# Cross-attention in a decoder layer: value products two steps behind the scores, the last head group's chunks in reverse, and a smaller lead of the max pass

### Which function is being tuned?

```python
q = (query @ Wq.T).reshape(B, Sq, H, dk).transpose(0, 2, 1, 3)     # Sq 2048, H 16, dk 16
k = (key @ Wk.T).reshape(B, Sk, H, dk).transpose(0, 2, 1, 3)       # Sk 1601
v = (value @ Wv.T).reshape(B, Sk, H, dk).transpose(0, 2, 1, 3)
scores = jnp.einsum('bhqd,bhkd->bhqk', q, k) / jnp.sqrt(jnp.float32(dk))
causal = jnp.tril(jnp.ones((Sq, Sk), dtype=bool))
scores = jnp.where(causal[None, None], scores, jnp.float32(-1000000000.0))
p = jax.nn.softmax(scores, axis=-1)
x = jnp.einsum('bhqk,bhkd->bhqd', p, v)
x = x.transpose(0, 2, 1, 3).reshape(B, Sq, D)
return x @ Wo.T
```

### What was edited?

Value products of a step are issued after the scores of the second step behind it, not the next one (`BEHIND`), and the copies of the sums and the `out` entries move back by the same one step. The last head group takes its chunks in the order 3, 2, 1, 0. The lead of the max pass at the start is 0.045 of its work and no longer 0.08. The weight halves that GpSimd splits follow the order of the chunks.

```diff
-CHUNKS = [(g, c) for g in range(NG) for c in range(NC)]
+CHUNKS = [(g, c if g < NG - 1 else NC - 1 - c) for g in range(NG) for c in range(NC)]
...
-START, RAMP = 0.08, 0.5
+START, RAMP = 0.045, 0.5
+BEHIND = 2
...
-    for step in range(-1, NSTEP + 2):
+    for step in range(-1, NSTEP + BEHIND + 1):
...
-            if place == 2 and step - 2 in LAST_OF:
-                entries.append(("out", STEPS[step - 2][0]))
+            if place == 2 and step - BEHIND - 1 in LAST_OF:
+                entries.append(("out", STEPS[step - BEHIND - 1][0]))
...
-                for n in range(NSTEP + 2):
+                for n in range(NSTEP + BEHIND + 1):
...
-                    if 1 <= n <= NSTEP:
-                        values(n - 1)
+                    if BEHIND <= n < NSTEP + BEHIND:
+                        values(n - BEHIND)
...
-                    if n - 1 in LAST_OF:
-                        copy_sums(rho - 1)
+                    if n - BEHIND in LAST_OF:
+                        copy_sums(LAST_OF.index(n - BEHIND))
```

### Where does the old version spend its time?

The page is one execution under the profiler, slowest core; times in us unless marked ns, Lnnn a source line. Parts: engine busy times, 40 slices in busy tenths (PEclk is TensorE's granted clock), DMA queues, the critical chain, the costliest instruction groups (busy, mean ns, idle before and its releaser), DMA issues. The chain is left out here.

```text
span 1214.0 us, 23047 instructions
## 1 busy us (share of the span) xinstructions
PE 1110.5 (91%) x8522; PEld 700.4 (58%) x8542; DVE 789.8 (65%) x1570; ACT 504.2 (42%) x664; POOL 257.9 (21%) x192
## 2 busy tenths in 40 slices
PE   3789999998859999999999999988999999999992
PEld 1557776776522333334333333268988888888981
DVE  5666666665859988888888887037645444444454
ACT  2344554554311466666666666833112111211220
POOL 3200000001400344244052334014640000000046
PEclk9899999999975999999999999987999999999996
DMA  6050000000295708635573420113951111111124
GB/s 202 1 200 1 0 0 0 0 0 27 92 174 115 132 2 278 80 87 186 127 131 106 174 70 2 70 70 142 424 190 53 43 52 43 52 43 52 35 83 143
DMA packets 59519, 111.73 MB, mean 92 GB/s; under 512 B 6014, under 2 KB 47935, under 8 KB 55999
## 3 DMA queue, kind: packets, MB, share of 16 engines
q1 hardware_dynamic: 56382, 102.46, 29.2%
q0 software_dynamic: 3072, 8.39, 2.1%
HBM read 66.40 MB, written 44.43 MB: 91 GB/s over the span
## 5 line engine op out<-in xcount | busy, mean ns | idle before, releaser
L859 DVE TENSOR_REDUCE mx_part<-p_ring 128x1 f32<-128x512 f32 (+4 forms) x640 | 333.8, 576 | 51.4 <-PE p_ring L762 32.6
L817 ACT ACTIVATE pw<-p_st 128x1024 f32<-128x1024 f32 (+4 forms) x296 | 258.1, 919 | 167.5 <-PE p_st L733 166.6
L762 PE MATMUL p_ring<-ks,qs 96*128 96x512 bf16 (+4 forms) x640 | 202.0, 357 | 21.1 <-DMA qs<-q_parts 12.9
L762 PEld LDWEIGHTS p_ring<-ks,qs 96*128 96x128 bf16 x640 | 59.1, 98 | 189.7 <-DVE mx_part L859 138.5
L733 PE MATMUL p_st<-qs,ks 98*128 98x512 bf16 (+4 forms) x592 | 159.2, 356 | 1.8 <-ACT pw L817 1.1
L1447 ACT ACTIVATE h<-p_h 128x1024 f32<-128x1024 f32 x52 | 53.2, 1023 | 231.0 <-PE p_h L1061 231.0
L750 PE MATMUL p_acc<-pw,vg 128*32 128x512 f32 (+4 forms) x1184 | 142.9, 555 | 2.5 <-POOL pw L845 2.0
L1061 PE MATMUL p_h<-xT,w_sb 128*128 128x256 bf16 x1104 | 124.6, 273 | 1.4 <-DVE xT L1459 0.4
L1074 PE MATMUL p_y<-w_sb,xhl 128*128 x1104 | 124.3, 273 | 0.0
L1061 PEld LDWEIGHTS p_h<-xT,w_sb 128*128 x1104 | 107.1, 98 | 16.6 <-issue 4.0
L1074 PEld LDWEIGHTS p_y<-w_sb,xhl 128*128 128x128 bf16 x1104 | 107.0, 98 | 12.0
(11 more groups left out here) (159 smaller groups left out, 1322.9 us busy)
## 6 DMA issues: line engine op xcount, KB each, us to landing
w_img<-w_shared SPq DMA_DIRECT2D x18, 1024.0 KB, 5.1
w_sb<-w_img SPq DMA_DIRECT2D x8, 2048.0 KB, 19.8
xhl<-in_L_ffn_routed_up SPq DMA_DIRECT2D x8, 1024.0 KB, 7.7
xhl<-in_L_ffn_routed_down SPq DMA_DIRECT2D x8, 1024.0 KB, 8.8
xb<-x_slots SPq DMA_DIRECT2D x26, 256.0 KB, 2.7
x_slots<-zeros SPq DMA_DIRECT2D x23, 256.0 KB, 3.3
y_slots<-ysb SPq DMA_DIRECT2D x23, 256.0 KB, 2.2
ks<-k_parts SPq DMA_DIRECT2D x24, 208.0 KB, 7.7
```

Of the source, the lines that this page charges most:

```text
L762: last = pe.matmul(bank[:, 0:w], qs[0:STACK, g % 2, h * T + i * P:h * T + (i + 1) * P], ks[0:STACK, g % 2, h * KT + k0:h * KT + k0 + w], s ...
L817: a.activation(pw[0:keys[j], n % PRING, 2 * pair:2 * pair + 2, off:CH], p_st[0:keys[j], pair, :, off:CH], ACT.Exp, scale=1.0 / 4.0).then_i ...
L859: v.reduce_max(mx_part[:, h * TPC + i % TPC, k0 // CH:k0 // CH + 1], bank[:, 0:w], AX_X).then_inc(s_taken, 1)
```

### How long did it take before?

| what | value |
|---|---|
| median of three runs | 1216.06 us (1214.12 to 1218.0) |
| the profiled execution, its own time | 1215.73 us |
| its span in the trace | 1214.0 us |
| TensorE matmuls busy | 1110.5 us (91%) |
| VectorE busy | 789.8 us (65%) |
| ScalarE busy | 504.2 us (42%) |
| GpSimd busy | 257.9 us (21%) |
| reductions of the max pass, VectorE, 640 | 333.8 us |
| exponentials, ScalarE, 296 | 258.1 us |

### What was expected?

It took cross-attention as bound by VectorE's max pass first, TensorE in the middle and ScalarE's exponentials near the end; -2 - 2 + 1.0 + 0.6 - 0.8 = -3.2 us gave 1213 us, range 1205 to 1220.

### Faster or slower?

The kernel now needs 1.6% more time.

The changed kernel takes 1236.33 us (median, 1231.06 to 1237.83) and the kernel before 1216.03 us: a ratio of 1.0159 with a 95% interval of 1.0123 to 1.0195. It is slower by about 20 us, outside the predicted range and on the side that had the smallest chance.

The account below looks back on a forecast made before the run.

Parts of the forecast that it names:

- the side that had the smallest chance: Whole kernel: slower by over 0.3%, chance 0.18, against 0.43 for faster and 0.39 for within 0.3%.
- The step that failed is the one on the start: Start of cross-attention: 12 us of VectorE's reductions leave the lead, most come straight back, VectorE stays the limit: -2 us.
- Values later, -2 us at most: Middle of cross-attention: values one step later find masked weights ready, saving at most the 2.0 us TensorE's matmuls waited.
- The reversed group, +0.8 us by the end alone: End of cross-attention: more short steps +1.0 us, one more copy of sums +0.6, narrower last value products -0.8.
- The other side that was named: Short diagonal steps at the end: 24 exponentials each wait 0.33 us for scores, adding 8 us, giving 1221 us.

### Why was the prediction wrong?

The main cause: the smaller start of the lead of the max pass, 0.045 of its work and not 0.08. With it alone the kernel before took 1235.35 us and not 1215.07; with 0.08 put back the changed kernel took 1215.71 us. The max pass then runs in bursts at its deadlines, with VectorE idle in between: from the first reduction to the fourth chunk of the first group VectorE stood idle for 29.3 us, before the change for 9.9 us, while the durations of its 177 reductions there add up to 100.7 and 100.5 us.

**The step that failed is the one on the start.** It said that the pieces which leave the lead come straight back at the deadlines (the steps by which the maxima of a chunk must be out), that VectorE stays the limit, and that the term is -2 us. The first part is what happened; what does not follow is that VectorE stays busy. (From 400 to 405 us, the window from which that was read, it still shows 5.00 of 5.00 us; its pauses lie on both sides of it.) The pieces come back all in one step: the order has 18 entries of the ring in step 0 and 21 in step 8, where the kernel before has 8 and 7. After such a burst the max pass is further along than the goal (share of the main pass plus lead) asks for, so the next three steps hold none. In those VectorE had 0.00 of 8 us of work (388 to 396 us) and 0.52 of 8 (424 to 432), and in the bursts the main pass waits: ScalarE had 0.52 of 12 us (412 to 424). Two engines that overlapped take turns. The order can be read ahead of time: the goal lay below the deadline, at about 0.05 of the pass against 0.08 in step 0, and at 0.12 against 0.16 in step 8. With the larger start it lay just above, and the pieces spread to between two and eight per step. The term measured +18.3 us: the first exponential came 7.0 us sooner after the first reduction, and the three chunks behind it took 101.1 us, not 75.8.

**A wait that the sum did not have.** The first rows of maxima go through DRAM. Before the change TensorE still had pieces of the lead to work on while they travelled; after it the lead was used up, and TensorE waited 4.27 us, VectorE 5.03 us. With the lead made to grow four times as fast from the same small start, so that no step was empty, the kernel took 1223.77 us: 12.6 of the 20 us came back by the medians, and 9.2 of 19.2 us between the two profiled executions. So the empty steps are about half to two thirds of the loss, and this wait, 4.8 us in that run, lies in what remains. The rest is not settled; TensorE stood at the half clock there until about 402 us, and that was not tried by itself.

**The clock.** In the stretch of 412 to 424 us TensorE ran 26 matmuls, 24 of them for the max pass, and 18 of its weight loads waited for a bank that VectorE had to free, 8.5 us in all; its granted clock averaged 0.68. Before the change it ran 70 there at 1.00. The clock fell to 0.50 at 416 us, after four us of such waits, and rose again at 427 us. The Trainium skill says in "TensorE: Matmul & The Clock Gate", section "What's actually happening", that the throttled state is the default and that activity releases it; the trace agrees, with 0.84 from 424 to 432 us, when scores and values ran without the bursts. From the first exponential to the fourth chunk the changed kernel had the half clock for 32 us, the kernel before for 8 us. What that costs by itself no run separates. There is one hint: two kernels with the larger start and the same order of work in the first group had it for 2.0 and 11.1 us, and the three chunks took 73.8 and 76.3 us. The kernel with the fast-growing lead had it for 25 us and was 9.0 us slower up to the fourth chunk than the kernel before; at that rate, an estimate from two executions, its clock would make nearly 5 us of these, about what the wait for the rows leaves.

**Values later, -2 us at most, by the waits for the mask.** The sum counted all 2.0 us of these waits as gone and also said that the wait for the last mask, 1.35 us of them, stays; both cannot hold. The waits fell from 2.0 to 0.2 us, that last one to 0.18 us. The sign was right: alone, this part took 1211.27 us, a ratio of 0.9968 with an interval of 0.9948 to 0.9988, so 3.8 us by the medians, with 2 us inside the interval; and the cross-attention became 2.2 us shorter in the trace, 1.1 us of it in the last group and 0.4 us in each of the two before that. In the first group the first three chunks were 0.4 us longer and the fourth 0.5 us shorter.

**The reversed group, +0.8 us by the end alone.** At the end it was near: with values later in both, the last group took 92.6 us with the reversal and 91.5 without, so +1.1 us. The last value products went from 1.06 to 0.43 us, 0.6 us less where 0.8 was forecast. But a second place was missed. The third group, whose last chunk now has to prepare the longest chunk, became 2.4 us longer (103.8 us, with the old order 101.4), by the same mechanism: seven entries of the ring at one deadline, then empty places. With the larger start put back in the changed kernel it was 3.8 us longer (105.2 us); there the granted clock also fell, to 0.66 over 5 us, which in the changed kernel stayed at 1.00.

**The other side that was named** was the wait of the short steps at the end, 8 us. ScalarE waited up to 0.97 us for scores there, 4.7 us in nine waits from 785 us to the end of the last group, but that group was no longer than before, 92.6 us. The slower side came from the start, which the prediction had counted as a gain.

### What carries over to other kernels?

Where one pass must keep ahead of another by deadlines and by a smooth goal, the goal has to lie above the deadlines everywhere; where it did not here, the work came in bursts and the engines took turns, though every engine's total work was unchanged. Print the number of pieces per step that the schedule gives before timing a smaller lead: zeros behind a large number are the sign. A shorter prologue is no gain by itself; read the point at which the next stage begins.

### What did the runs show of the hardware?

A small transfer took longer while large ones were on the DMA engines. Issues of the kernel after, in two windows (KB each, us from issue to landing). The first was issued at 365.8 us, with two loads of 1 MB of experts' weights still on their way (DMA share 0.83 from 366 to 374 us), the second at 387.9 us, with the engines nearly free (0.03 until 389.4 us):

```profile
neg_rows<-neg SPq DMA_DIRECT2D x1, 8.0 KB, 8.0
```

```profile
neg_rows<-neg SPq DMA_DIRECT2D x1, 8.0 KB, 1.4
```

The same 8 KB took 8.0 and 1.4 us; no run moved the large loads to test it. The Trainium skill, in "DMA: Bandwidth & Descriptors", section "Latency and other measured facts", gives the access to HBM 0.2 us on average and 2 us at high load; the trace agrees in direction, and the difference here, 6.6 us, is larger.

A TensorE that reads as busy can be one that waits: at 376 to 386 us it shows 9.98 of 10 us for 27 matmuls, at the half clock, and 14 of its weight loads waited for a bank from VectorE, 6.4 us in all. The count of instructions and the clock tell it, not the busy time. VectorE's reductions did not change with that clock: in the changed kernel those of 512 columns up to the fourth chunk took 683 ns on average at the half clock (33 of them) and 684 ns at the full one (77).
